# Two zeroing transfers held until the fourth and the eighth gather have landed

## The diff under test

The sync queue issues the transfer for packs 11 to 27 once the fourth gather has landed, and the one for packs 28 to 47 once the eighth has; before, the latter was issued at `rows_done`, and the former when the shared expert's last result was in PSUM (`y_turned[2]`). `gathered[i]` counts 16 for each landed gather into slot i of the ring; `NG` is 8.

```diff
             zero_packs(0)
             zero_packs(1)
 
-            sp.wait_ge(rows_done, 2)
+
+            sp.wait_ge(y_turned[2], NP)
+            sp.wait_ge(gathered[3], 16)
+            zero_packs(2)
+            sp.wait_ge(gathered[NG - 1], 16)
             zero_packs(3)
-            sp.wait_ge(y_turned[2], NP)
-            zero_packs(2)
 
 
             sp.wait_ge(dn_done, ITEMS)
```

## The computation

```python
# the four blocks, each on layer-normed x
x = x + _L0_xattn_ref(_layernorm(x), itok, ctx, ctx, ctx)   # 4 hashed experts, weights from ctx
x = x + _L0_ffn_ref(_layernorm(x), gate_w, w11, w33, w22, sw1, sw2, sw3)
x = x + _L1_xattn_ref(_layernorm(x), ctx, mask)             # masked attention
x = x + _L1_ffn_ref(_layernorm(x), ...)                     # 8 experts, top 2, and a shared one

# _L0_ffn_ref
w, idx = _gate(xf, gate_w)                  # top 6 of 32, by groups
c = jnp.zeros((T, E)).at[jnp.arange(T)[:, None], idx].add(w)
g = jnp.einsum('td,eid->tei', xf, w11)
u = jnp.einsum('td,eid->tei', xf, w33)
act = jax.nn.silu(g) * u
y = jnp.einsum('tei,te,edi->td', act, c, w22)
shared = jax.nn.silu(xf @ sw1.T) * (xf @ sw3.T) @ sw2.T
return (y + shared).reshape(x.shape)
```

## Baseline

| what | us |
|---|---|
| median of 3 runs (396.08 to 399.57) | 397.79 |
| the profiled execution: its time, its span | 398.83, 397.1 |
| busy: PE, DVE, ACT, POOL | 331.0, 256.0, 170.9, 164.3 |
| sync queue issues the third and fourth transfer of zeros (2,560 KB, 2,176 KB) | 98.55 to 103.59 |
| landing of those two, from issue | 12.5 and 19.8 |
| TensorE's granted clock in 100 to 104, 104 to 108, 108 to 112, 112 to 116 | 1.00, 0.82, 0.50, 0.83 |
| busy share of the DMA engines, same stretches | 1.03, 1.01, 1.07, 1.08 |
| VectorE's load of its first eight offsets (L1285), on the chain at 115.49 | 1.97 |

### Profiler output for the unedited kernel

How to read it: one execution, slowest core, us unless ns; L and a number is a source line. 1 busy time by engine, 2 the same in 40 slices (tenths; PEclk the granted TensorE clock), 3 DMA queues, 4 the chain that set the end, 5 groups by cost and what they waited for, 6 DMA issues and landing times.

```text
span 397.1 us, 6032 instructions
## 1 busy us (share of the span) xinstructions
PE 331.0 (83%) x1595; PEld 264.8 (67%) x1595; DVE 256.0 (64%) x722; ACT 170.9 (43%) x394; POOL 164.3 (41%) x191
## 2 busy tenths in 40 slices
PE   7898987889499999997999993007698969899895
PEld 6687766768278888885786872004477858688683
DVE  4999774895325666563687773599587635758272
ACT  3636554621056666664443330004367713434242
POOL 4346662100755555277776565021122213322241
PEclk9999999998879999999999999555699999999899
DMA  7996010544993222132332225893020134355403
GB/s 221 416 420 257 1 55 0 186 186 145 281 348 113 83 80 80 43 101 99 107 108 80 84 87 165 319 400 127 0 79 9 33 79 112 92 114 102 99 1 106
DMA packets 25920, 53.77 MB, mean 135 GB/s; under 512 B 2720, under 2 KB 18976, under 8 KB 24864
## 3 DMA queue, kind: packets, MB, share of 16 engines
q1 hardware_dynamic: 21280, 40.81, 31.9%
q0 software_dynamic: 4608, 12.59, 9.4%
HBM read 38.58 MB, written 8.52 MB: 119 GB/s over the span
## 4 chain that ended last, share of the span: by engine, by line
PE 43%; DVE 16%; DMA 16%; POOL 7%; ACT 7%; issue 6%; SPq 2%; DVEq 1%; ACTq 0%; POOLq 0%
PE ps L1720 14%; PE ps L1734 6%; DMA coef<-coef_dram 4%; DMA ctx_sb<-ctx_dram 4%; PE ps L1436 4%; DMA xg<-hn_dram,row_from 4%; PE ps L1438 4%; PE ps L1437 4%; POOL ye_dram L520 3%; PE ps L1703 2%; DMA w_raw<-w_dram 2%; SPq L427 2%; PE ps L1728 2%; DVE prod L921 2%; PE ps L1677 2%
## 5 line engine op out<-in xcount | busy, mean ns | idle before, releaser
L1720 PE MATMUL ps<-wx,xs 128*128 x316 | 83.5, 387 | 0.9 <-DVE act_e L1267 0.4
L492 POOL TENSOR_TENSOR act_lo<-act,act_hi 128x512 fp32r<-128x512 f32 x34 | 47.2, 1402 | 81.4 <-ACT act_hi L616 60.8
L513 POOL DMA_INDIRECT xg<-hn_dram,row_from x48 | 46.0, 958 | 53.9 <-DVE row_from L1150 27.5
L1720 PEld LDWEIGHTS ps<-wx,xs 128*128 128x128 f32 x316 | 57.0, 194 | 8.5 <-issue 2.7
L520 POOL DMA_INDIRECT ye_dram<-y_pack,row_to x48 | 47.2, 983 | 26.0 <-DVE y_pack L1278 16.8
L1734 PE MATMUL ps<-wx,actT_e 128*128 x158 | 47.9, 386 | 0.0
L1260 DVE COPY actT_e<-ps 128x128 f32<-128x128 f32 x79 | 22.9, 290 | 36.0 <-PE ps L1728 35.2
L1278 DVE SCALAR_TENSOR_TENSOR y_pack<-ps,in_item,y_pack 128x256 f32 x79 | 38.1, 483 | 11.4 <-issue 4.6
L1436 PE MATMUL ps<-hT_hi,w_hi 128*128 128x512 f32 x88 | 35.8, 407 | 6.5 <-DVE prod L921 4.4
L1468 PE MATMUL ps<-ident,hn 128*128 128x128 f32 x64 | 13.8, 333 | 31.9 <-DVE hn L877 29.9
L753 ACT ACTIVATE xs<-xgT 128x256 f32 x79 | 32.7, 414 | 9.5 <-ACT xgT L746 2.1
(11 more groups left out here) (205 smaller groups left out, 676.6 us busy)
## 6 DMA issues: line engine op xcount, KB each, us to landing
wx<-wx_dram SPq DMA_DIRECT2D x8, 1536.0 KB, 14.4
y_in<-ye_dram SPq DMA_DIRECT2D x4, 1536.0 KB, 11.7
w_raw<-w_dram SPq DMA_DIRECT2D x11, 384.0 KB, 5.6
coef<-coef_dram SPq DMA_DIRECT2D x7, 512.0 KB, 8.9
y_pack<-zeros SPq DMA_DIRECT2D x1, 2560.0 KB, 12.5
y_pack<-zeros SPq DMA_DIRECT2D x1, 2176.0 KB, 19.8
x<-x_dram SPq DMA_DIRECT2D x4, 256.0 KB, 4.0
ctxT_a<-ctxT_dram SPq DMA_DIRECT2D x4, 256.0 KB, 6.9
```

Of the source, the lines that this page charges most:

```text
L492: pool.tensor_tensor(act_lo[:, s, h, :], act[:, b, :], act_hi[:, s, h, :].bitcast(F32), ALU.subtract).then_inc(act_lo_done[j], 1)
L513: pool.indirect_dma_start(out=xg[:, c % NG, :], out_offset=None, in_=hn_dram, in_offset=bass.IndirectOffsetOnAxis(ap=row_from[:, c:c + 1], ...
L1720: mm = pe.matmul(ps[:, 2 + i % 2, 0:2 * P], xs[:, i % 2, P * c:P * c + P], wx[:, bass.ds(w_at[i] + 2 * P * c, 2 * P)], start=(c == 0), sto ...
```

## Expected

The bound was taken to be the arrival of the first gathered rows. An earlier start of 3.6 us plus 2 us of clock, less a give-back leaving 4.1 to 5.6, made about 4.8 off 397.8: 393.0 us, range 390.6 to 396.2.

## Measured

Run time went down by 1.1%.

| what | before | after |
|---|---|---|
| median, us (20 executions each) | 398.92 (395.12 to 402.82) | 395.18 (391.18 to 398.68) |
| ratio, 95% interval | | 0.9887 (0.9856 to 0.9917) |
| the profiled execution: time, span, us | 398.83, 397.1 | 391.18, 389.4 |
| TensorE's first turn of gathered rows, from the start of the span | 107.81 | 102.44 |
| fourth turn | 113.61 | 106.27 |

The kernel became 1.13% faster, 4.5 us of 398.9 by the ratio (3.3 to 5.7). The ratio leaves out executions over 1.5% slower than the fastest of their kernel, 2 of the 20 before and 6 of the 20 after; the medians of all are 3.7 us (0.94%) apart.

A forecast was written before the change was run, and what follows sets the result against it.

The forecast's parts named there:

- Main cause: At the first gathers: they share the DMA engines with two zeroing transfers, 4.7 MB; moved, the first lands near 102.3 us.
- The start: TensorE's first turn of gathered rows, after reading its first offsets: about 104.2 us against 107.8 us, 3.6 us earlier.
- The clock: TensorE over the first three items: without its idle stretch of 5.6 us, another 2 us saved from the slow clock.
- The give-back at gathers five to eight: Smaller zeroing starts near 106.3 us on top of these gathers; between 4.1 and 5.6 us of gain should be left.
- the gain carries to the end: After the eighth gather: items run one after another on TensorE, then GpSimd's scatters follow, so the gain stays.
- The danger named: Gathers five to eight, behind 2.2 MB of zeros, land later than 8.5 us, stopping TensorE; all given back, 398 us.

## Looking back

### Why the prediction came out right, and which of its steps were off

The forecast was 393.0 us (390.6 to 396.2), 4.8 us off the time before, with a chance of 0.60 for more than 1%. Measured were 395.18 us, 4.5 us by the ratio of 0.9887 (0.9856 to 0.9917); part of the distance to 393.0 is the kernel before, whose median over 20 executions is 398.92 and not 397.79, the median of the three that the forecast started from. Whether the gain is over 1% stays open: the interval is 0.8 to 1.4%.

**Main cause: it held.** The kernel became faster because its first gathers no longer meet the two large zeroing transfers. The prediction said that they are late because they share the DMA engines with 4.7 MB of zeros. With the transfers held, TensorE turned the first rows 3.1 us after GpSimd issued their gather, and not 8.4 us. GpSimd issued it at nearly the same time in both traces (99.35 and 99.45 us), and VectorE's work beside it was alike (2.61 and 2.78 us busy in 100 to 104 us), so neither accounts for the delay. That it is the meeting with the zeros that counts, and not their order or a somewhat later start alone, a run showed: with the two transfers in the new order and started later, but without the waits for gathers, the first rows came as soon after their issue, the fourth gather took 8.05 us to land, TensorE stopped for 4.95 us, and the kernel was no faster (0.9989, 0.9949 to 1.0029). "Share" is not quite what the zeros and the gathers do: before the change 2 packets of the gathers moved up to 106 us, against 757 of the zeros in 103 to 106 us alone.

**The start: undersized.** The first turn was put 3.6 us earlier, at 104.2 us, because TensorE must load its offsets first and VectorE's like load had taken 1.97 us. It came 5.4 us earlier, at 102.44 us: with no zeros in motion TensorE's load took 0.78 us. The price had been read from a load that ran during the zeros. Nor does the load come behind the earlier matmuls, as the forecast had it: it began at 100.3 us after and at 100.4 us before, while they ran to 100.95 and 102.21 us. So the landing of the rows alone set the first turn.

**The clock: about right, by the traces alone.** The slow clock over the first three items had been put at 2 us. From the first to the fourth turn the time fell from 5.80 to 3.83 us, 2.0 us as forecast; the granted clock of 108 to 112 us went from 0.50, the lower of the two levels (1.2 GHz), to 1.00. The run that was to show this term by itself, the kernel before with idle matmuls on TensorE during the wait, did not: the second gather stopped TensorE for 2.21 us, the clock fell all the same, and the time stayed (1.0013, 0.9975 to 1.0050).

**The give-back at gathers five to eight: right in kind and in where it ends, undersized by itself.** As the zeros now start on top of these gathers, up to 1.5 us of a lead of 5.6 us were to go, and the eighth turn was to come between 4.1 and 5.6 us earlier. It came 5.0 us earlier, but 2.3 us of a lead of 7.3 us had gone, in stops of 0.92 and 1.71 us at the sixth and seventh turn. With both transfers held until the eighth gather had landed these stops were gone and the eighth turn came another 3.1 us sooner, counted from the first gather's issue, so they are the zeros' doing.

**The step that failed: "the gain carries to the end".** Behind the eighth turn the items were to run one after another on TensorE, and nothing was put down for a loss there. They did not run undisturbed. Behind the tenth turn ScalarE's and TensorE's loads of their second eight offsets took 1.94 and 2.35 us, as the later of the two transfers was under way; TensorE waited 1.29 us, and the lead fell from 5.0 to 3.4 us. With that transfer held until the loads were over, they took 0.55 and 0.60 us and the eleventh turn came 1.6 us sooner, counted from the first gather's issue. Before the change the slow load was hidden: it ran at 100.3 us, while everything waited for the first gather. The trace of before had the evidence, one load of 2.2 us and the later ones near 0.6 us in the same line; the longest and the median of that line would have shown it.

That the start was put 1.8 us too late did not show in the sum, as the gathers five to eight set the eighth turn anyway and took the larger lead back; that these two errors nearly cancel was luck. What the traces lack of the forecast 4.8 us is the 1.5 us of the loads. From the eleventh turn the lead of 3.4 us did carry: it is 3.4 us at the last scatter and 3.9 us when the chain waits for `ctx_sb`, within the 3.3 to 5.7 us of the timed runs. The remaining 3.9 us between the two profiled spans arose in the last layer, and nothing ties them to the change: from the write of `coef_dram` to the end it took 81.7 us before and 77.8 us after, but between 79.3 and 80.2 us in the four other kernels traced, two with the transfers held and two without.

The danger named, gathers five to eight landing later than 8.5 us and giving all back, did not come: of these four the longest took 7.1 us. A landing short of 8.5 us can be enough to give all back, though: in the run with the new order but no waits for gathers the fourth gather's landing in 8.05 us was.

### What to carry to other kernels

A bulk transfer that nobody needs soon should start where the small transfers beside it are well ahead of the engine that consumes them, not merely after the first of them: what counts is how many microseconds of work lie ready when they turn slow. Here landings of up to 7.1 us cost TensorE 2.6 us with the first bulk transfer behind the fourth gather, and one of 7.4 us cost it 0.34 us with both behind the eighth. After such a move, look for everything else that runs during the bulk transfer at its new place, small register loads too, since one that was hidden in the old wait may stand on the path now. And when a term is priced from one instruction, compare that one with the median of its line, as it may have run beside the very transfer that is being moved.

### What the runs showed of the hardware that I had not expected

**A gather beside the running bulk transfer started late; it did not flow slowly.** In the kernel before, the first gather was issued at 99.45 us, and the gathers had no packet in 100 to 103 us, 2 in 103 to 106 us and 141 in the next 3 us, with the zeros' queue still at 70.6% of the engines. With the transfers in the new order but no waits for gathers there was the same hole, 9 packets from 108 to 112 us. The Trainium skill, "DMA: Bandwidth & Descriptors", section on queues, rings and completion order, says that each engine takes turns between the queues it has work for, packet by packet. The later stretch agrees with that (34.2% of the engines for the gathers beside the zeros' 70.6%); the hole shows that for some microseconds there was nothing of the gathers to take turns with, or that it got no turn. Which of the two, the traces do not show, and it was not tried.

**A load of eight offsets from SBUF into registers took 0.54 to 0.85 us, and mostly 1.7 to 2.5 us while a large transfer is in motion**, on ScalarE, TensorE and VectorE alike; four loads in the last microseconds of a transfer took 0.56 to 0.85 us. The Trainium skill, in the section on latency and other measured facts of the same page, puts the floor of such a load (`tensor_load`) at about 600 ns. The medians here are near that, 0.60 us on VectorE and 0.69 to 0.73 us on TensorE, and a little under it on ScalarE, 0.55 us; the slow ones, up to four times as long, are those during the zeros.
